# Moving edge-weight chunks between stages of a four-layer GNN kernel, and its output into column pieces

**Profiler page.** One profiled execution on the slowest core, in us unless ns is written; L12 is line 12 of the kernel. 1 busy time (PEld: TensorE's weight loads), 2 busy tenths in 40 slices (PEclk: granted clock), 3 DMA queues, 4 the chain that ended last, 5 costly groups with the idle time before them and its releaser, 6 DMA issues.

```text
span 168.3 us, 3325 instructions
## 1 busy us (share of the span) xinstructions
PE 159.2 (95%) x955; PEld 117.9 (70%) x957; DVE 128.5 (76%) x315; ACT 119.7 (71%) x312; POOL 97.6 (58%) x92
## 2 busy tenths in 40 slices
PE   7999999998699999979899999999999999999991
PEld 2347793744499999857577777777777786999660
DVE  1848949995459899565999999999999947655521
ACT  3174557975598778568999999999999961376101
POOL 3591094699896899259777767777677621000100
PEclk9999999999999999999999999999999999999998
DMA  5999999982976340000000580000000000000002
GB/s 136 329 415 362 419 424 430 417 312 70 432 331 249 84 171 0 0 4 0 0 2 2 160 343 0 0 0 0 0 4 0 0 0 0 4 0 0 0 4 62
DMA packets 5035, 21.73 MB, mean 129 GB/s; under 512 B 797, under 2 KB 1309, under 8 KB 3230
## 3 DMA queue, kind: packets, MB, share of 16 engines
q1 hardware_dynamic: 4846, 21.31, 33.3%
q10 hardware_dynamic: 176, 0.25, 0.5%
HBM read 21.30 MB, written 0.26 MB: 128 GB/s over the span
## 4 chain that ended last, share of the span: by engine, by line
PE 88%; ACT 3%; DVE 3%; POOL 2%; issue 1%; DVEq 0%
PE bank L1084 12%; PE bank L1046 9%; PE bank L933 6%; PE bank L973 5%; PE bank L1099 4%; PE bank L1071 4%; PE bank L1184 4%; PE bank L1096 4%; PE bank L1086 4%; PE bank L1075 4%; PE bank L951 3%; PE bank L913 2%; PE bank L1031 2%; PE bank L1033 2%; PE bank L1032 2%; PE bank L1018 2%
## 5 line engine op out<-in xcount | busy, mean ns | idle before, releaser
L410 POOL TENSOR_TENSOR ac_lo<-prod,ac_hi 128x512 fp32r<-128x512 f32 x31 | 40.0, 1291 | 14.7 <-ACT ac_hi L525 14.7
L519 ACT ACTIVATE ysel<-oh,cols 128x128 f32 (+1 forms) x96 | 31.2, 391 | 0.0
L1084 PE MATMUL bank<-ysel,prod 128*128 128x384 f32 x64 | 25.9, 486 | 0.1
L341 POOL TENSOR_TENSOR rstd<-ve,neghalf 128x1 f32<-128x1 f32 x5 | 3.1, 615 | 30.8 <-DVE ve L612 30.8
L374 POOL TENSOR_SCALAR tpw<-tpw,cols 128x256 f32<-128x256 f32 x19 | 20.4, 1090 | 0.4 <-ACT tpw L434 0.4
L525 ACT ACTIVATE ac_hi<-prod 128x512 fp32r<-128x512 f32 x31 | 19.4, 625 | 0.6
L434 ACT ACTIVATE tpw<-bank 128x512 f32<-128x512 f32 x29 | 15.3, 603 | 5.1 <-PE bank L933 5.0
L1086 PEld LDWEIGHTS bank<-oh,prod 128*128 128x128 f32 x64 | 12.1, 189 | 8.5
L1046 PEld LDWEIGHTS bank<-hT,w 128*128 128x128 f32 x128 | 16.3, 191 | 1.6 <-ACT hT L440 0.4
L815 DVE TENSOR_TENSOR prod<-bank,tpw 128x384 f32<-128x384 f32 x32 | 17.4, 543 | 0.0
L1046 PE MATMUL bank<-hT,w 128*128 128x128 f32 x128 | 16.6, 275 | 0.0
(11 more groups left out here) (182 smaller groups left out, 370.7 us busy)
## 6 DMA issues: line engine op xcount, KB each, us to landing
w<-in_w SPq DMA_DIRECT2D x8, 1024.0 KB, 21.5
l2w<-in_l2w SPq DMA_DIRECT2D x2, 2048.0 KB, 8.5
wqk<-in_wqk SPq DMA_DIRECT2D x2, 1024.0 KB, 6.8
src_i<-in_srow SPq DMA_DIRECT2D x2, 1024.0 KB, 4.9
wv<-in_wv SPq DMA_DIRECT2D x1, 1024.0 KB, 9.7
wout<-in_wout SPq DMA_DIRECT2D x1, 1024.0 KB, 14.7
brow<-in_brow SPq DMA_DIRECT2D x1, 512.0 KB, 11.2
xs<-in_x SPq DMA_DIRECT2D x1, 256.0 KB, 3.2
```

The source lines that it names most:

```text
L410: pool.tensor_tensor(ac_lo[b][:, :], prod[b][:, 1:5, :].rearrange("p q u -> p (q u)"), ac_hi[b][:, :], ALU.subtract).then_inc(ac_left, 1)
L519: last = act.activation(ysel[k][:, m, :], one, ACT.Copy, scale=y_of(c, m + 1))
L1084: pe.matmul(P[7][:, 0:384], p[:, 0, :], ysel[k][:, :, :].rearrange("p m n -> p (m n)"), start=first, stop=last, skip_group_check=True)
```

**Old kernel.**

| what | value |
|---|---|
| measured, median of 3 | 169.4 us |
| the profiled execution's own time | 170.02 us |
| its span in the profile | 168.3 us |
| granted TensorE clock, mean | 0.996 |
| busy: TensorE / VectorE / ScalarE / GpSimd | 95% / 76% / 71% / 58% |
| end of the last copy to `un`; both output DMAs issued | 165.10; 165.18 us |
| the two output DMAs, issue to landing | 2.4 and 2.7 us |

**Task.**

```python
h = relu(layernorm(x)); x = x + L0(h)     # masked attention of 8 heads, projection, norm, MLP 512-2048-512
h = relu(layernorm(x)); x = x + L1(h)
h = relu(layernorm(x)); x = x + L2(h)     # (1+eps)*h + segment_sum(h[src], dst), then 512-1024-512
h = relu(layernorm(x)); x = x + L3(h)     # relu(h@W1+b1)@W2+b2, plus its aggregation
# L1, per edge e (y0: 1, y1: 3 numbers of edge_attr_4):
tpw = silu_mlp(edge_attr_8) @ W_mlp4      # (4096, 512), split into w1..w4; depends on no layer before
s0, s1 = lift(x)[src]
p1 = w1*s0*y0;  p2 = (w2*s0) x y1;  p3 = w3*s1*y0;  p4 = w4*(s1 . y1)/sqrt(3)
out = lin(segment_sum([p1, p4], dst)), lin(segment_sum([p2, p3], dst))
```

**Patch.**

- Two chunks fewer of `paths` before the projection (chunks 8 and 9 instead of 8 to 11), the same eight between projection and second norm (10 to 17), two after the norm (18 and 19), and so two more after the MLP (20 to 25). Chunks 30 and 31 move from before the first gather to after it.
- On GpSimd, the add of a bias row to `xs` moves from before the second norm's root to behind it, and five instead of six scalings stand ahead of the root. The scalings of chunks 30 and 31 move into the message loop, behind the first two `ac_lo`; VectorE scales 24 and 25 ahead of `xup_lo`, where before it scaled 28 and 29 behind it.
- On ScalarE, the `ysel` groups of chunks 0 and 1 move into the last two MLP steps and that of chunk 2 to just behind the MLP.
- The output goes as two column pieces, 128 and 384 columns, both on SyncE's queue; the first is issued when its columns are written.

```diff
-T_V, T_SOFT, T_ATTN, T_PROJ, T_NORM2, T_MLP, T_NORM3, T_HT = 4, 6, 8, 12, 20, 22, 26, 28
-Y0_A, Y0_B = 6, 12
+T_V, T_SOFT, T_ATTN, T_PROJ, T_NORM2, T_MLP, T_NORM3, T_HT, T_LIFT = 4, 6, 8, 10, 18, 20, 26, 28, 30
+Y0_A, Y0_B = 5, 12
...
-        y0_by_dve = (28, 29)
-        y0_by_pool = tuple(c for c in range(T_MLP, EC) if c not in by_dve + y0_by_dve)
+        y0_by_dve = (24, 25)
+        y0_late = (30, 31)
+        y0_by_pool = tuple(c for c in range(T_MLP, EC) if c not in by_dve + y0_by_dve + y0_late)
...
+            sp.wait_ge(out_ready[0], 1)
+            sp.dma_start(out_d[:, 0:128], un[:, 0:128]).then_inc(out_sent, 16)
             sp.wait_ge(out_ready[0], 2)
             sp.wait_ge(out_ready[1], 2)
-            sp.dma_start(out_d[0:64, :], un[0:64, :]).then_inc(out_sent, 16)
+            sp.dma_start(out_d[:, 128:512], un[:, 128:512]).then_inc(out_sent, 16)
...
-            pool.tensor_tensor(xs[:, :], xs[:, :], brow[:, 1, :], ALU.add).then_inc(hb_ready, 1)
...
             root(3)
             pool.wait_ge(h_ready, 3)
+            pool.tensor_tensor(xs[:, :], xs[:, :], brow[:, 1, :], ALU.add).then_inc(hb_ready, 1)
             pool.wait_ge(hb_ready, 2)
...
                 pool.tensor_tensor(ac_lo[b][:, :], prod[b][:, 1:5, :].rearrange("p q u -> p (q u)"), ac_hi[b][:, :],
                                    ALU.subtract).then_inc(ac_left, 1)
+                if c < len(y0_late):
+                    times_y0(y0_late[c])
...
                     round_w2(n)
+                else:
+                    weigh(n - F0B, n - F0B, True)
...
-            weigh(0, 0, True)
-            tpw_out(range(T_MLP, T_NORM3))
+            weigh(2, 2, True)
+            tpw_out(range(T_MLP, T_NORM3 - 1))
             act.wait_ge(hT_ready, 3)
             act.activation(hT[:, 2:4, :], P[1][:, 0:256], ACT.Copy).then_inc(hT_act, 1)
-            tpw_out(range(T_NORM3, T_HT))
+            tpw_out(range(T_NORM3 - 1, T_NORM3))
...
-            tpw_out(range(T_HT, EC - 1))
+            tpw_out(range(T_NORM3, T_LIFT - 1))
             first_product(0, 0)
-            tpw_out(range(EC - 1, EC))
-            weigh(1, 1, True)
+            tpw_out(range(T_LIFT - 1, T_LIFT))
             first_product(1, 1)
-            for k in range(2, UNROLL):
-                rounded(k - 2, k - 2)
-                first_product(k, k)
-                weigh(k, k, True)
-            rounded(UNROLL - 2, UNROLL - 2)
+            tpw_out(range(T_LIFT, EC))
+            first_product(2, 2)
+            rounded(0, 0)
+            first_product(3, 3)
+            weigh(3, 3, True)
+            rounded(1, 1)
+            rounded(2, 2)
...
-            act.dma_start(out_d[64:128, :], un[64:128, :]).then_inc(out_sent, 16)
...
             tpw_out(range(T_NORM3, T_HT))
+            for c in y0_by_dve:
+                times_y0(c)
             dve.wait_ge(nscale_ready, 1)
...
-            dve.wait_ge(y0_pool, Y0_B + len(y0_by_pool))
+            dve.wait_ge(y0_pool, Y0_B + len(y0_by_pool) + len(y0_late))
...
-            paths(range(T_HT, EC))
+            paths(range(T_HT, T_LIFT))
...
             gather_lo(0, 0)
             gather_lo(1, 1)
+            paths(range(T_LIFT, EC))
             for k in range(2, UNROLL):
...
                 if c == LAG:
-                    pe.wait_ge(*taken(EC - 2))
-                    pe.wait_ge(*taken(EC - 1))
+                    pe.wait_ge(*taken(EC - 3))
...
+                    pe.wait_ge(*taken(EC - 1))
```

More of the change, by code:

```diff
@@ L489, in _, with weigh @@
             tpw_out(range(T_NORM2 - 2, T_MLP))
+            act.wait_ge(oh_ready, EC)
+            def weigh(c, k, first):
+                if not first:
+                    act.wait_ge(scattered, c - UNROLL + 1)
+                one = oh[:, bass.ds(c, 1), :].rearrange("p a n -> p (a n)").bitcast(f32)
+                for m in range(3):
+                    last = act.activation(ysel[k][:, m, :], one, ACT.Copy, scale=y_of(c, m + 1))
+                last.then_inc(ysel_ready, 1)
             for j in range(F0B):
@@ L511, in first_product @@
                 act.activation(tdot[k][:, :], P[k][:, 128:256], ACT.Copy, scale=y_of(c, 1)).then_inc(t0_ready, 1)
[L513 to L520, removed]
             def rounded(c, k):
@@ L526, in rounded @@
                                ACT.Copy).then_inc(ac_rounded, 1)
-            act.wait_ge(oh_ready, EC)
-            weigh(0, 0, True)
-            tpw_out(range(T_MLP, T_NORM3))
+            weigh(2, 2, True)
+            tpw_out(range(T_MLP, T_NORM3 - 1))
             act.wait_ge(hT_ready, 3)
             act.activation(hT[:, 2:4, :], P[1][:, 0:256], ACT.Copy).then_inc(hT_act, 1)
-            tpw_out(range(T_NORM3, T_HT))
+            tpw_out(range(T_NORM3 - 1, T_NORM3))
             act.wait_ge(nscale_ready, 1)
@@ L593, in _ @@
                 act.activation(un[:, 128 + m:512:3], P[5][:, (m - 1) * 128:m * 128], ACT.Copy).then_inc(out_ready[1], 1)
-            act.wait_ge(out_ready[0], 2)
-            act.wait_ge(out_ready[1], 2)
-            act.dma_start(out_d[64:128, :], un[64:128, :]).then_inc(out_sent, 16)
         @block.vector
@@ L818, in messages @@
                 dve.tensor_tensor(p[:, 5, :], t[:, :], w[:, 3, :], ALU.mult).then_inc(prod_ready, 1)
-            for c in y0_by_dve:
-                times_y0(c)
             dve.wait_ge(y0_in, len(y0_in_mlp) + len(y0_by_dve))
```

**Effect.** The kernel now needs 1.1% less time.

| | before | after |
|---|---|---|
| median, first measurement | 169.24 us (4 runs) | 167.65 us (167.34 to 168.22, 4 runs) |
| ratio to before, 95% interval | | 0.9889 [0.9855, 0.9923] |
| the profiled execution's own time | 170.02 us | 168.22 us |
| its span | 168.3 us | 166.5 us |
| granted TensorE clock, mean | 0.996 | 1.0 |

The kernel is 1.6 us faster.

What follows compares the result with a forecast made beforehand. The prediction took TensorE, busy 95% of the span, to bound the kernel, so only its few waits counted. Its sum was 169.4 - 2.2 + 0.5 + 0.4 = 168.1 us, with a range from 167.1 to 169.2.

Steps and rivals of the forecast that it cites:

- The transposes start about 2.2 us earlier: Second norm: with less GpSimd work ahead of the root, TensorE's transposes start near 41.9 us instead of 44.11, gaining 2.2 us.
- The pair that comes back after the MLP costs 0.5 us: After the MLP: the moved chunk pair costs 0.89 us, partly filling idle time but waiting for banks; 0.5 us booked.
- The start of the message loop costs 0.4 us: Message loop start: two chunks drained before ScalarE's first rounding and two GpSimd scalings between `ac_lo` pieces cost 0.4 us.
- the later first rounding that the prediction feared: Message loop start: ScalarE drains chunks 30 and 31 before its first rounding; part of the feared stall of over 3 us.
- the way to a slower kernel with a stall of over 3 us: Loop start: VectorE's wait for late scalings plus later rounding eat the gain, about 170.5 us; chance 0.07 slower by over 0.5%.
- 0.9 was booked: Second norm's transposes to message loop: 0.5 us for the returning pair and 0.4 us for the loop's start.
- For the output I book nothing: Kernel end: first piece issued earlier, but the larger second is issued when both were before; no gain booked.

**Why the prediction was right in its direction and size, and where its sum was off.**

The main cause of the gain is GpSimd's program order at the second norm. Before the change GpSimd did a bias add of 2.27 us and six scalings ahead of the norm's inverse root, and the root started 2.47 us after the variance was written; TensorE idled 1.43 us for it. With only this order edited in the kernel before (the add behind the root, five scalings ahead of it), the kernel took 167.75 us, ratio 0.9873 [0.9825, 0.9921]; all of the change together gave 0.9889 [0.9855, 0.9923]. In the traces, free of the scatter at the kernel's start, the order is worth 1.48 us, and the whole change 1.72. With only this order put back in the changed kernel the ratio was 0.9971 [0.9937, 1.0006]. The prediction named this cause, and the measured 167.65 us lies inside its range around 168.1, but terms of its sum were off. The stretches below start at GpSimd's add to `un`, the last thing it does ahead of this order, and end at the fourth `ac_lo` scatter of the message loop, from where all kernels run alike up to the output.

- **"The transposes start about 2.2 us earlier."** Right: 2.29 us, counted from GpSimd's add to `un` (13.15 to 10.86). The order alone brings 1.48 of it; then TensorE's own eight chunks hold the transposes. The other 0.8 us needs the pair of chunks fewer ahead of the projection, as the prediction had it: TensorE has to be free by then. With the old order that pair brings nothing at the norm (13.16 us, TensorE idle for 2.3). The way to the 2.2 us was in part luck. The prediction has the five scalings run from 32.2 to 40.7 us, but its own prices, 4.89 us for the first two and 0.9 us for each other, end at 39.8. They took 8.42 us and ended at 40.57: 1.90, 2.80, 1.96, 0.92 and 0.92 us. Three of them, not two, were slow: those that now run beside VectorE's building of the one-hot rows `oh`, since GpSimd starts them earlier.
- **"The pair that comes back after the MLP costs 0.5 us."** Right: from the first pair after the MLP to the third norm's transposes it is 3.12 us instead of 2.54, with 0.57 us of waiting for a bank.
- **"The start of the message loop costs 0.4 us."** The mechanism was right, its size too small, and this is a term of the sum that failed: from the third norm's transposes to the fourth `ac_lo` scatter the kernel lost 0.58 us (14.62 to 15.20), and the scalings of chunks 30 and 31 alone cost 0.79 us there, as the changed kernel without them shows (166.85 us, ratio 0.9827 [0.9787, 0.9866]). Without them the stretch from the first scatter fell from 7.74 to 6.95 us, below the 7.23 of before, so the earlier `ysel` groups and the other moves at the lift together gain some 0.3 us, the later first rounding that the prediction feared included, and the scalings spend more than that. They stand in the chain of waits, 0.94 us each, which runs through GpSimd alone for 5.7 us there. VectorE's wait for them ahead of its loop, which the prediction named as the way to a slower kernel with a stall of over 3 us, went with them in that run, so it cost no more than these 0.79 us.
- **What it had no term for.** From the second norm's transposes to the first chunk pair after the MLP another 0.23 us went, at the MLP's start: VectorE's first `hid_lo` (the low part of the hidden values) took 0.54 us instead of 0.29, and the first matmul of the MLP's second product waited for it. With GpSimd's old order in the changed kernel it took 0.29 us, and with the new order and no chunk moved 0.29 and 0.35; what lengthens it was not tried. So the stretch costs 1.39 us in all (44.42 to 45.81) where 0.9 was booked.
- **"For the output I book nothing."** Wrong, the term put at nothing: the prediction looked only at when the last piece is issued, which did not move against the last copy, and booked no change from there to landing, which went from 2.7 to 1.9 us. The tail from the last copy to the end fell from 3.20 to 2.38 us. With the old form put back in the changed kernel it was 3.17 again, and the ratio 0.9948 [0.9915, 0.9981] against 0.9919 [0.989, 0.9947] and 0.9889 for the changed kernel. The tail is shown by eight profiles, with 2.33 to 2.40 us for the new form and 3.17 to 3.24 for the old; in the time alone the intervals overlap.

So the misses partly cancel, 0.5 us more given back and 0.8 us more gained at the end, and that the total came out within 0.5 us is partly luck. By the stretches the moved chunks as a whole are a loss: they bring 0.8 us at the second norm and cost 1.4 later. The kernel before with only GpSimd's order and the output form changed, and no chunk moved, took 167.48 us, ratio 0.9869 [0.9828, 0.991], beside 168.11 us, 0.9919 [0.989, 0.9947], for the changed kernel; its stretches from the add to `un` to the fourth `ac_lo` scatter sum to 56.10 us against 56.70. In the times the intervals overlap.

Whether it is the single queue, the column pieces, or the 192 KB left for the last DMA that shortens the tail was not tried. Nor was it tried how much of the order's gain is the add's and how much the one scaling's.

**What to carry to other kernels.**

Look at what an engine off the critical path does, in its own program order, ahead of a tiny operation that everything waits for: a 0.57 us root was held for 2.5 us by adds and scalings that nobody needed yet, and taking one add and one scaling away from ahead of it brought 1.48 us, where the whole change brought 1.72. Filler work moved from one wait to another is paid for where it lands; compare the stretch it leaves with the stretch it enters, and keep it off the engine through which the chain of waits runs there. When output DMAs end the kernel, take the time from the last copy to the end of the span as a term of its own, for it depends on the form of the DMAs and not only on when they are issued.

**What the runs showed of the hardware.**

- GpSimd's scalings of one shape took 0.92 us each in the median and up to 2.96 us while VectorE built the `oh` one-hot rows from two SBUF operands; the first two took 4.89 us together in the kernel before. VectorE is slowed too: the three VectorE instructions took 4.17 us beside the bias add and the scalings, and 3.68 us with that add gone from ahead of them, and a `hid_lo` of one shape took from 0.27 to 0.69 us in the MLP of that kernel, where GpSimd also works. The Trainium skill, page "SBUF — State Buffer", section "Who interferes with whom", says that a VectorE instruction with two SBUF inputs contends with a GpSimd instruction that reads SBUF; these durations agree.
- The last output DMA landed 1.9 us after its issue as 192 KB in the second of two column pieces on one queue, and 2.4 and 2.7 us after it as two halves of 128 KB on two queues; two issued at the same moment took 0.55 and 0.57 us to issue, one alone 0.34. The Trainium skill, page "DMA: Bandwidth & Descriptors", section "Issuing engines are not separate DMA queues", says that DMAs from several engines run on the same 16 DMA engines, and that issuing from more than one only saves issue time. The trace agrees, and the saving is small: side by side the pair's issue took 0.57 us, where two issues on one queue took 0.35 and 0.34. In the new form the first of them was over before the last copy, so only 0.34 us of issue was left behind it. What lengthens the issue of the pair was not tried.
- The twelve warm-up matmuls at the start, the same in every kernel here, took 4.06 to 5.30 us from one profile to the next, and all that follows shifts with them: the start of GpSimd's add to `un` less their duration is 25.6 to 25.8 us in all eight profiles (30.96 minus 5.30, 29.64 minus 4.06). The profile gives the granted clock as 1.00 for that stretch in all of them, but the matmuls' own times show both of its levels. They have 512 columns each. In the kernel before all twelve start 0.43 us apart, 1.2 columns a nanosecond, which is the lower level, 1.2 GHz. In the changed kernel with GpSimd's old order, the one with 4.06 us, the first seven start 0.43 us apart and the last five 0.22, which is the upper, 2.4 GHz. So the warm-up is short where the clock rises early in it; what sets that moment was not tried. The shift, up to 1.2 us, is large beside the effects measured here, and it explains why the span with only the order edited (165.8 us, warm-up 4.33) lies below that of the kernel with more of the gain (166.1 us, warm-up 5.30).
